# Winograd-form matmul chain on 8 cores: the S2 product of the second phase run through all eight chunks at once, the last four chunks by product, half the warm-up zeros

### What does this kernel compute?

```python
w = L0_cond_weight[itok_B_3_7]                 # per-sample 2048 x 2048 matrix
x = x + einsum('bsi,boi->bso', x, w)
A, Bm = lora_As[itok_B_0_23], lora_Bs[itok_B_0_23]   # rank 16
x = x + (einsum('bti,oi->bto', x, W) + b) + 2 * ((x @ A) @ Bm)
```

### What was edited?

S2T2 leaves the list of products that go chunk by chunk. In each block's second phase it is issued for all eight chunks in a row, after the first two products of the first chunk; the other three products go on chunk by chunk. Four chunks at the end of the last block, not three, go by product. The rank-16 matmuls of the second phase come at chunk 3 instead of 6. ScalarE waits for S2 itself, not for the chunk's sums, ahead of the split of an S2 operand. The zeros for the warm-up are 512 columns and not 1024, and both operands of the warm-up matmuls are read from them.

```diff
--- before.py
+++ after.py
@@ -43,10 +43,11 @@
 
 
 FIRST_PHASE = [("S3T3", S3_1, T3), ("A11B11", A11_1, B11), ("S1T1", S1_1, T1)]
-SECOND_PHASE = [("A12B21", A12_2, B21), ("A22T4", A22_2, T4), ("S2T2", S2, T2), ("S4B22", S4_2, B22)]
-
-
-SECOND_PHASE_END = [SECOND_PHASE[i] for i in (2, 3, 1, 0)]
+S2_PRODUCT = ("S2T2", S2, T2)
+SECOND_PHASE = [("A12B21", A12_2, B21), ("A22T4", A22_2, T4), ("S4B22", S4_2, B22)]
+
+
+SECOND_PHASE_END = [SECOND_PHASE[i] for i in (2, 1, 0)]
 
 C11, C12, C21, C22 = range(4)
 ADDED_TO = {"S3T3": [C22], "A11B11": [C11], "S1T1": [C22], "S2T2": [C12, C21, C22], "S4B22": [C12],
@@ -81,12 +82,14 @@
     FILL = 3
     H_AT = 8
     FIRST_TILES = 8
+    S2_PLACE = 2
+    LOW_RANK_AT = 3
     BIAS_ROW = 3 * P // 4
     SUMS_AT = {KT - 1: (0, 1), KT: (2, 3), KT + 2: (4, 5), KT + 3: (6, 7), KT + 5: (8, 9), KT + 7: (10, 11)}
     A_AT = {12: 0, 14: 1, 22: 2, 23: 3, 24: 4, 25: 5, 26: 6, 27: 7}
     H_AFTER = {21: 0, 22: 1, 23: 2, 24: 3, 25: 4, 26: 5, GP - 1: 6}
     ADD_AHEAD = RING - 2
-    TOGETHER = 3
+    TOGETHER = 4
     W0_SPLIT_ORDER = [(GP - 3) % SLOTS0, (GP - 2) % SLOTS0, (GP - 1) % SLOTS0]
 
 
@@ -140,9 +143,15 @@
         if n == len(chunks) - TOGETHER:
             operands += [(n + i, *use) for use in SECOND_PHASE_END for i in range(TOGETHER)]
         elif n < len(chunks) - TOGETHER:
-            operands += [(n, *use) for use in (FIRST_PHASE if phase == 0 else
-                                               SECOND_PHASE if q < PAIRS - 1 else SECOND_PHASE_END)]
-    chunk_operands = [[i for i, op in enumerate(operands) if op[0] == n] for n in range(len(chunks))]
+            for place, use in enumerate(FIRST_PHASE if phase == 0 else
+                                        SECOND_PHASE if q < PAIRS - 1 else SECOND_PHASE_END):
+                if phase == 1 and q == 0 and place == S2_PLACE:
+
+                    operands += [(n + i, *S2_PRODUCT) for i in range(PAIRS)]
+                operands.append((n, *use))
+
+    chunk_operands = [[i for i, op in enumerate(operands) if op[0] == n and op[1] != S2_PRODUCT[0]]
+                      for n in range(len(chunks))]
 
     adds_after = {}
     adds = []
@@ -165,7 +174,7 @@
 
     sums_before = {}
     for n in range(SUMMED_EARLY, len(chunks)):
-        at = max(chunk_operands[n][0] - 2, RING)
+        at = max(chunk_operands[n][0] - (2 if n < len(chunks) - TOGETHER else 1), RING)
         if chunks[n][:2] == (1, 0):
             adds_at = chunk_operands[chunks.index((0, 1, PAIRS - 1))][0] + ADD_AHEAD
             if chunk_operands[n - SUMMED_BEFORE_ADDS][0] - 2 < adds_at < at:
@@ -480,7 +489,10 @@
                     act.wait_ge(w0_used, GP)
                 else:
                     act.wait_ge(w1_used, used(i - RING, TT - 1))
-                act.wait_ge(w1_sum, sums_until(n))
+                if operands[i][1] == S2_PRODUCT[0]:
+                    act.wait_ge(s2_done, chunks[n][0] * PAIRS + chunks[n][2] + 1)
+                else:
+                    act.wait_ge(w1_sum, sums_until(n))
                 act.activation(w1_split[i % RING][0][:], operand_raw(i), ACT.Copy).then_inc(w1_hi_done, 1)
 
             def b_hi():
@@ -685,7 +697,7 @@
                                          scalar=eye_sb[rows, P:P + 1], in1=h_raw[rows, :],
                                          op0=ALU.mult, op1=ALU.add).then_inc(h_ready, 1)
 
-            dve.memset(x_part(1, KT - 2, KT).bitcast(F32), 0.0).then_inc(zeros_ready, 1)
+            dve.memset(x_part(1, KT - 1).bitcast(F32), 0.0).then_inc(zeros_ready, 1)
             dve.wait_ge(rows_loaded, 16)
 
             for first_col, last_col, which, per_id in ((GP, GP + 2, 0, 2 * ADAPTER_ROWS), (0, GP, 0, ADAPTER_ROWS),
@@ -800,7 +812,7 @@
                 if i == WARM:
 
                     pe.wait_ge(w0_first[0], 16)
-                mm = pe.matmul(warm[:], x_part(1, KT - 2)[:, 0:P], x_part(1, KT - 1), start=(i == 0),
+                mm = pe.matmul(warm[:], x_part(1, KT - 1)[:, 0:P], x_part(1, KT - 1), start=(i == 0),
                                stop=(i == WARM + FILL - 1))
             mm.then_inc(zeros_used, 1)
 
@@ -878,7 +890,7 @@
                 block, phase, q = chunks[n]
                 if i == H_AT:
                     add_h(PAIRS - 1)
-                if q == PAIRS - 2 and i == chunk_operands[n][0]:
+                if q == (PAIRS - 2, LOW_RANK_AT)[phase] and i == chunk_operands[n][0]:
 
                     if phase == 0:
                         if block == 0:
```

### What did one profiled run look like?

The page is one execution under the profiler, slowest core; times in us unless marked ns, Lnnn a source line. Parts: engine busy times, 40 slices in busy tenths (PEclk is TensorE's granted clock), DMA queues, the critical chain, the costliest instruction groups (busy, mean ns, idle before and its releaser), DMA issues.

```text
span 352.2 us, 4001 instructions; the slowest of 8 cores (349.8 to 352.2 us)
## 1 busy us (share of the span) xinstructions
PE 345.8 (98%) x1520; PEld 286.2 (81%) x1520; DVE 223.9 (64%) x335; ACT 137.8 (39%) x194; POOL 38.5 (11%) x39
## 2 busy tenths in 40 slices
PE   7999999999999999999999999999999999999995
PEld 6888888888888888888888888888888888888884
DVE  2554242282357777541389999986689988777452
ACT  2533323172143343321252355844427334744420
POOL 3442221212211222111000000000000000000000
PEclk9999999999999999999999999999999999999999
DMA  4889683323221314313352773734332899971056
GB/s 146 214 254 248 221 195 119 95 86 119 67 112 63 119 60 121 118 60 87 123 179 91 156 231 97 174 123 148 132 136 89 177 214 185 234 149 29 2 128 111
DMA packets 13635, 47.66 MB, mean 135 GB/s; under 512 B 1680, under 2 KB 2064, under 8 KB 13488
## 3 DMA queue, kind: packets, MB, share of 16 engines
q1 hardware_dynamic: 8832, 29.71, 33.4%
q0 software_dynamic: 4784, 17.70, 16.4%
HBM read 43.21 MB, written 4.19 MB: 135 GB/s over the span
## 4 chain that ended last, share of the span: by engine, by line
PE 98%; DVE 0%; issue 0%
PE bank L754 49%; PE bank L869 14%; PE bank L870 14%; PE bank L874 14%; PE bank L803 2%; PE bank L767 2%; PE bank L776 1%; DVE x_lo L688 0%; PE bank L855 0%; PE bank L854 0%; PE bank L853 0%; DVE c L651 0%
## 5 line engine op out<-in xcount | busy, mean ns | idle before, releaser
L754 PE MATMUL bank<-x_hi,w_hi 128*128 128x512 f32 x256 | 98.6, 389 | 0.0
L754 PE MATMUL bank<-x_lo,w_hi 128*128 128x512 f32 x256 | 98.6, 389 | 0.0
L754 PE MATMUL bank<-x_hi,w_lo 128*128 128x512 f32 x256 | 98.6, 389 | 0.0
L874 PE MATMUL bank<-w_lo,x_hi 128*128 128x512 f32 x221 | 86.0, 389 | 0.0
L870 PE MATMUL bank<-w_hi,x_lo 128*128 128x512 f32 x221 | 86.0, 389 | 0.0
L869 PE MATMUL bank<-w_hi,x_hi 128*128 128x512 f32 x221 | 86.0, 389 | 0.0
L484 ACT ACTIVATE w_hi<-w_raw 128x512 fp32r<-128x512 f32 x96 | 56.8, 628 | 61.9 <-PE bank L874 30.5
L563 DVE TENSOR_TENSOR w_lo<-w_raw,w_hi 128x1024 fp32r<-128x1024 f32 x28 | 34.2, 1223 | 61.4 <-ACT w_hi L459 61.3
L629 DVE TENSOR_TENSOR w_lo<-w_raw,w_hi 128x512 fp32r<-128x512 f32 x96 | 62.5, 685 | 16.9 <-ACT w_hi L484 16.9
L459 ACT ACTIVATE w_hi<-w_raw 128x1024 fp32r<-128x1024 f32 x28 | 29.6, 1058 | 81.1 <-PE bank L754 80.8
L754 PEld LDWEIGHTS bank<-x_hi,w_hi 128*128 128x128 f32 x256 | 48.0, 188 | 10.1
(11 more groups left out here) (56 smaller groups left out, 190.1 us busy)
## 6 DMA issues: line engine op xcount, KB each, us to landing
w_raw<-w1T SPq DMA_DIRECT2D x16, 768.0 KB, 5.2
w_raw<-w1T SPq DMA_DIRECT2D x16, 512.0 KB, 5.3
y<-c SPq DMA_DIRECT2D x15, 256.0 KB, 9.4
x_raw<-xT SPq DMA_DIRECT2D x5, 512.0 KB, 5.9
x_raw<-xT SPq DMA_DIRECT2D x4, 256.0 KB, 4.5
x_last<-xT SPq DMA_DIRECT2D x1, 512.0 KB, 5.9
w_raw<-w0T,index POOLq DMA_INDIRECT x28, 4.4
b_raw<-bias SPq DMA_DIRECT2D x1, 256.0 KB, 6.6
```

What stands on the lines that cost most here:

```text
L754: mm = pe.matmul(bank[:], w0_split[g % SLOTS0][w_part][:, place], x_part(x_low, k), start=(k == 0 and not w_part and not x_low), stop=(k = ...
L874: mm = pe.matmul(bank[:], x_hi, w_lo[:], start=False, stop=ends, skip_group_check=goes_on)
```

### How fast was the old version?

| what | value |
|---|---|
| measured, median of 3 | 354.66 us |
| profiled execution, its own time | 354.0 us |
| its span, slowest core (core 6) | 352.2 us |
| spans of the 8 cores | 349.8 to 352.2 us |
| core 6: TensorE / VectorE / ScalarE busy | 345.8 / 223.9 / 137.8 us |
| core 6: waits of TensorE, all | 2.0 us, once: for the zeros of L688 |
| core 0: waits of TensorE, all | 2.0 us for the zeros; 0.3 us for w_lo of L629, at 212.8 us |
| warm-up, start and length: core 6, core 0, core 3 | 1.99 + 8.25; 1.99 + 7.29; 1.99 + 7.21 us |
| DMA, mean over the span | 135 GB/s |
| granted TensorE clock, mean by core | 0.998 to 1.000 |

### Faster or slower?

The edit saved 0.58% of the run time.

The kernel after takes 352.62 us (median of 5, 352.48 to 352.97) against 354.66 us before (median of 5, 354.4 to 354.99). The ratio is 0.9942, 95% interval 0.9928 to 0.9956: faster by 2.0 us. The spans of its cores are 349.9 to 350.7 us, against 349.8 to 352.2.

The account below looks back on a forecast made before the run. The prediction took TensorE to bound the kernel from the warm-up to the last product. It summed 354.66 - 0.35 (zeros) + 0.04 (half-width matmuls) = 354.35 us and predicted 354.3 us, range 353.8 to 354.8.

Parts of the forecast that it names:

- TensorE has no wait to remove: Warm-up to last product: TensorE waits once, 2.0 us for the zeros at the start, so relieving VectorE wins nothing.
- the last addition and its store hang on the last matmul as before: End of the kernel: the last addition and its store still follow the last matmul; no gain counted there.
- 0.04 us for the six more half-width matmuls: End of the kernel: 24 matmuls of 256 columns instead of 18, 0.12 us each against 0.23 for a full one: +0.04 us.
- 0.35 us for them: Start: half the zeros take about 0.46 us, not 0.91; warm-up starts some 0.45 us earlier, of which 0.35 is taken.
- the granted clock: Warm-up: if the clock's rise stays put, a low-clock matmul replaces a high-clock one; only about 0.25 us is left.
- S2T2's run: Second phases: the reordering makes no 512-column matmul costlier and relieves VectorE at phase ends, but wins nothing.
- strongest way to the other side: S2 run: late loads empty the ring of 9 once per block; TensorE waits about 1 us, 355.4 us; slower chance 0.09.

### Why was the prediction wrong?

**The end behind the last matmul was taken as fixed, and it is where most of the gain is.** The forecast was 354.3 us, and 352.62 was measured. The prediction said that TensorE has no wait to remove, so that the reordering and the fourth chunk by product can win nothing; that the last addition and its store hang on the last matmul as before; and it added 0.04 us for the six more half-width matmuls. This is the step that failed: it asked when the last store is issued and not how long it takes to land, and so put a change of the end at nothing. From the last addition to the end of the span the cores took 4.05 us on average before the change and 3.30 after; on the slowest core of each it was 4.48 and 3.33. With the last four chunks by product instead of three and nothing else changed, the kernel took 352.93 us against 354.36, and this stretch was 3.00 us. With the whole change but three chunks by product it took 354.21 against 354.36, and the stretch was 4.32 us. So the fourth chunk in the last groups is the main cause: 1.4 to 1.5 of the 2.0 us by itself.

**What the fourth chunk does is to set the stores of the last 10 us further apart.** A tile of 128 x 512 outputs (256 KB) is complete when its group's matmuls are through: every 2.04 us with three chunks, every 2.72 us with four (additions of full tiles on core 6: 341.49 and 343.53 us before, 341.78 and 344.50 after). With the whole change in place but the last seven stores held back to their old distances, the kernel took 354.03 us against 354.28 (ratio 0.9987, 0.9977 to 0.9998) and the stretch was 4.31 us. With only the last three held so, it took 353.01 us against 354.21 (0.9967, 0.9955 to 0.9978), stretch 3.16 us: the same last three stores land in 3.0, 2.5 and 2.3 us instead of 4.1, 3.6 and 3.5 (means of the 8 cores), because the four before them have left earlier. The whole train of stores counts, not its last wagon. A held store is both closer to its neighbours and closer to the end, and no run held the four older ones alone; so which of the two counts, and whether those four would be enough, isn't shown.

**The zeros were sized about right.** The prediction took 0.35 us for them. They take 0.48 us instead of 0.91, TensorE starts 0.53 us earlier, and the first product comes 0.45 us earlier on average (9.55 to 9.10 us), 0.37 on the slowest core. Alone they gave a ratio of 0.9993 (0.9983 to 1.0003), about 0.25 us, which the interval doesn't tell from nothing. Two things take part of the earlier start. The first is the granted clock, which the prediction had named. On the slowest core it reached the upper of its two levels (2.4 GHz) 7.9 us after the start of the span before the change and 7.7 after, though the warm-up began 0.53 us earlier; the spacing of the warm-up matmuls falls there from 0.43 to 0.23 us, and the 23 of them took 8.41 us against 8.25. The moment differs between the cores of one execution, 5.2 to 8.2 us before and 4.4 to 7.7 after (means 6.3 and 5.7), so for the mean of the cores no loss to it is shown. The Trainium skill, page "TensorE: Matmul & The Clock Gate", section "Part 1: The HAM clock gate", says that the moment of the rise doesn't follow the start of the kernel and varies from run to run; the spread between these cores agrees with that. The second is the weights: on three of the eight cores after the change the warm-up ends before the first of them land, and TensorE waits 0.3 to 0.5 us; before, this happened on one core, for 1.1 us.

**S2T2's run is worth nothing that can be measured, as predicted.** The middle, from the first product to the last addition, is 337.76 us before and 337.93 after. The run and the half zeros together, with three chunks by product, gave a ratio of 0.9995 (0.9984 to 1.0007). The prediction's strongest way to the other side was that weights load late behind the run. VectorE's waits for them did grow, from 3.4 to 5.4 us in the second layer on the slowest core, and the ring of nine slots covered them: after the warm-up TensorE shows no wait there, and on the other cores one of 0.3 us (before the change also one, on another core).

**What doesn't add up fully.** The fourth chunk (ratio 0.9958) and the zeros (0.9993) make 0.9951 together, 1.7 us, and the whole change 0.9942, 2.0 us. The difference lies inside the intervals. The two profiled executions are 1.5 us apart on their slowest cores and 1.0 us on the mean of the cores: 0.45 at the start and 0.75 at the end, less 0.17 that the middle is longer. With the last three stores held, the end was as short as in the kernel after, and the ratio was still 0.9 us worse (0.4 us by the times alone); the kernel after wasn't run again beside it, so this stays open. What slows dense stores down was not isolated either: whether it is the memory, its sharing by two cores, or the rows of 1 KB of the two half-tile stores next to the 2 KB ones.

### What carries over to other kernels?

When one engine is busy from end to end, look at the microseconds behind its last instruction on every core, and at how long the last stores take to land against the fastest of their kind in the same trace. If they are slow while the DMA engines are busy at a low rate, the stores ahead of them may be too dense: finish the output tiles at longer intervals (more work per group at the end), and test it by delaying stores alone. Here larger final groups cost six more half-width matmuls, an estimated 0.04 us, and gave 1.4 to 1.5 us. Sending one quarter of the last block's output some 25 us ahead of the end, with the last groups as short as before, gave nothing at the end (4.32 us against 4.05).

### What did the runs show of the hardware?

The end is not a fixed cost. End of each core, 0 to 7, in us:

```
before                 4.38 4.36 | 3.10 3.14 | 4.28 4.34 | 4.48 4.34
half zeros alone       4.54 4.44 | 4.76 5.07 | 3.26 3.23 | 4.11 4.00
after, three by prod.  4.94 4.72 | 3.63 3.75 | 4.27 4.35 | 4.41 4.51
seven stores held      3.97 4.02 | 3.77 3.76 | 5.28 5.17 | 4.18 4.30
four by product alone  2.98 3.39 | 2.96 3.26 | 3.25 2.71 | 2.72 2.74
```

The second row is the kernel before with half the zeros and nothing else, the third the whole change with three chunks by product, the fourth the whole change with the last seven stores held back to their old distances, the fifth the kernel before with four chunks by product and nothing else. In the four kernels with dense stores the two cores of a pair (0 and 1, 2 and 3, and so on) end within 0.3 us of each other, while the pairs of one execution differ by up to 1.8 us. With the stores further apart the agreement is gone: cores 4 and 5 of the last row ended in 3.25 and 2.71 us. Half zeros alone and three by product ran on the same chip, and the quick pair is another, so it isn't the cores. All cores run the same program, so something outside the core seems to set the rate of dense stores; no run isolates it. The Trainium skill, page "HBM Reference", section "Specifications (TRN2)", says that the two cores of a pair share one domain of memory and its bandwidth of about 716 GB/s; the agreement inside the pairs where the end is long fits that. The mean rate is far below it: 256 KB in 2.04 us is 128 GB/s a core, 257 a pair, by this kernel's own numbers. The page "DMA: Bandwidth & Descriptors" of the Trainium skill, section "Latency and other measured facts", says that the access to memory, 0.2 us on average, goes to 2 us at high load, and that the fixed part of a DMA's time shrinks with a lighter load. The last store of 128 KB landed in 2.3 us or 3.5 us, by when the stores 3.5 to 11 us ahead of it had left; that could be of this kind, though no run here tells the latency from the rate.

The time of a held store doesn't show where it is held. With the last three put back the end stays at 3.16 us, and the time is 0.4 us above the kernel after (0.9 by the ratios, 0.9967 against 0.9942). With the four before them put back too the end is 4.31 us, and another 0.7 us are lost by the ratios (0.9987), 1.0 by the times; the intervals of these two ratios meet at 0.9977 to 0.9978.
